# Row sums of an adjacency matrix by VectorE reductions of the loaded rows in place of a second load and ScalarE sums

### What does this kernel compute?

```python
h = relu(layernorm(x))
x = x + (adj @ (h @ W + b)) / adj.sum(-1, keepdims=True)
h = relu(layernorm(x))
q, k, v = h @ Wq.T + bq, h @ Wk.T + bk, h @ Wv.T + bv
w = adj * exp(q @ k.T)
x = x + (w / w.sum(-1, keepdims=True)) @ v
```

### Which lines change?

VectorE reduces each chunk of rows as it lies in `rows` (16 blocks of 32 rows by 128 columns a partition group, so 2,048 elements a partition) to 16 partial sums, and adds the two column halves. TensorE brings these to one row per partition with four matmuls against shifted selection matrices, a new side operation "r", whose result VectorE inverts. `nat`, its loads, `row_sums`, `sum_rows` and `turn_sums` are gone. Side operations of the first and last batch, some layer-norm work and some steps of the start move. The core of the diff:

```diff
-SIDE = {(6, 1): ("y", 1, 0), ...
+SIDE = {(5, 3): ("r", 1, 0), (13, 3): ("r", 1, 1), (6, 1): ("y", 1, 0), ...
-        (0, 2): ("h", 0, 2), (1, 1): ("h", 0, 3), ...
+        (0, 1): ("h", 0, 2), (0, 3): ("h", 0, 3), ...
+FIRST = {(0, 1): None, (0, 3): None, (1, 1): ("h", 0, 2), (1, 3): ("h", 0, 3), (2, 2): ("z", 0, 2),
+         (3, 1): ("z", 0, 3), (3, 3): ("v", 0, 4)}
+LAST = {(1, 3): None, (2, 2): ("z", 0, 2), (3, 1): ("z", 0, 3), (3, 3): ("v", 0, 4)}
-H0 = {9: (2, 0), 10: (2, 1), 11: (2, 2), ...
+H0 = {12: (2, 2), 13: (2, 3), 14: (2, 4), 0: (1, 5), 2: (1, 6), 3: (1, 7)}
+H0_AHEAD = {10: (2, 0), 11: (2, 1)}
...
             def load_rows(chunk):
                 if chunk > 1:
                     sp.wait_ge(a_t_ready, 4 * (chunk - 1))
+                    sp.wait_ge(part_ready, chunk - 1)
-            def load_nat(a, k):
...
-            def row_sums(a, k):
...
             def invert_sums(a, c):
-                ...
+                dve.wait_ge(sums_done, nth(NC, a, c))
+                dve.reciprocal(rinv0[:, :], bank_t[:, 0:QT]).then_inc(rinv0_ready, 1)
...
+            def add_rows(chunk):
+                h = chunk % 2
+                dve.wait_ge(rows_in[h], (chunk // 2 + 1) * LOAD)
+                dve.wait_ge(parts_ready, chunk // 2)
+                dve.tensor_reduce(part[:, h], rows[:, h], AXIS, ALU.add).then_inc(part_ready, 1)
+                if h:
+                    dve.wait_ge(part_ready, chunk + 1)
+                    dve.wait_ge(sums_done, chunk // 2)
+                    dve.tensor_tensor(parts[:, :], part[:, 0], part[:, 1],
+                                      ALU.add).then_inc(parts_ready, 1)
...
-                    if t == 1 and b > 0:
-                        output(b - 1, 1)
                     side_lo(side_at(b, t - 1, 3))
+                    if t == 1 and b > 0:
+                        output(b - 1, 1)
...
                         transpose_tile(n)
+                        if t % 4 == 3:
+                            add_rows(n // 4)
...
-            def sum_rows(n):
...
-            def turn_sums():
...
             def bank_free(kind, a, n):
+                if kind == "r" and n == 0:
+                    pe.wait_ge(v_lo_ready, nth(KT, a, -1))
+                elif kind == "r":
+                    pe.wait_ge(v_lo_ready, nth(KT, a, 3))
...
                 elif kind == "y" and n % 2 == 0:
-                    pe.wait_ge(v_lo_ready, nth(KT, a, 2 * n - 1))
+                    pe.wait_ge(rinv0_ready, nth(NC, a, n // 2))
...
+                if kind == "r":
+                    pe.wait_ge(pick_ready, 1)
+                    pe.wait_ge(parts_ready, nth(NC, a, n))
+                    bank_free(*op)
+                    for q in range(G):
+                        mm = pe.matmul(bank[:, 0:QT], pick[:, R * (G - 1 - q):R * (G - 1 - q) + P],
+                                       parts[:, QT * q:QT * q + QT], start=(q == 0), stop=(q == G - 1))
+                    mm.then_inc(sums_done, 1)
```

More of the change, by code:

```diff
@@ L8 @@
 ACT = mybir.ActivationFunctionType
+AXIS = mybir.AxisListType.X
 P = 128
@@ L18 @@
 HALVES = 6
-SIDE = {(6, 1): ("y", 1, 0), (6, 3): ("y", 1, 1), (8, 1): ("h", 1, 0), (8, 3): ("h", 1, 1),
+SIDE = {(5, 3): ("r", 1, 0), (13, 3): ("r", 1, 1), (6, 1): ("y", 1, 0), (6, 3): ("y", 1, 1), (8, 1): ("h", 1, 0), (8, 3): ("h", 1, 1),
         (9, 3): ("v", 1, 0), (10, 3): ("v", 1, 1), (11, 2): ("z", 1, 0), (12, 1): ("z", 1, 1),
         (12, 3): ("v", 1, 2), (13, 2): ("v", 1, 3), (14, 1): ("y", 1, 2), (14, 3): ("y", 1, 3),
[1 row of a table removed]
[1 row of a table added]
         (3, 1): ("v", 0, 4), (4, 1): ("v", 0, 5), (4, 3): ("v", 0, 6), (5, 2): ("v", 0, 7)}
-SUMS = {1: [(1, 1)], 3: [(1, 2)], 4: [(1, 3)], 6: [(1, 4), (1, 5)], 8: [(1, 6)], 10: [(1, 7)], 14: [(2, 0)]}
-H0 = {9: (2, 0), 10: (2, 1), 11: (2, 2), 12: (2, 3), 14: (2, 4), 0: (1, 5), 2: (1, 6), 3: (1, 7)}
-XB = {11: (2, 0), 13: (2, 1), 1: (1, 2), 5: (1, 3)}
+FIRST = {(0, 1): None, (0, 3): None, (1, 1): ("h", 0, 2), (1, 3): ("h", 0, 3), (2, 2): ("z", 0, 2),
[3 more added lines that the diff above has]
+H0_AHEAD = {10: (2, 0), 11: (2, 1)}
+XB = {11: (2, 0), 14: (2, 1), 1: (1, 2), 5: (1, 3)}
 X1B = {8: (1, 0), 9: (1, 1), 0: (0, 2), 2: (0, 3)}
-STATS = {3: (0, 2), 4: (2, 4), 8: (4, 6), 10: (6, 8)}
+STATS = {2: (0, 2), 4: (2, 4), 8: (4, 6), 10: (6, 8)}
 def build(nc, x, adj, w0, b0, wq, bq, wk, bk, wv, bv, out):
@@ L51, in build @@
     adj_v = adj.rearrange("b (c q k r) (h g w) -> b c h g r (q k) w", c=NC, q=G, k=QT, r=R, h=NC, g=G)
-    nat_v = adj.rearrange("b (c g k r) m -> b c k g r m", c=NC, g=G, k=QT, r=R)
     x_v = x.rearrange("b (c g k r) d -> b c g r k d", c=NC, g=G, k=QT, r=R)
@@ L67, in build @@
         rows = sb("rows", [P, 2, G * QT, W])
-        nat = sb("nat", [P, 2, N])
         a_t = sb("a_t", [P, RING, Q])
@@ L80, in build @@
         g_lo = sb("g_lo", [P, CH, Q], F32R)
-        rsum = sb("rsum", [P, KT])
         rinv0 = sb("rinv0", [P, QT])
@@ L110, in build @@
         ones = sb("ones", [P, P])
-        ones_r = sb("ones_r", [P, P], F32R)
-        sums = sb("sums", [P, Q])
+        pick = sb("pick", [P, 7 * R])
+        part = sb("part", [P, 2, G * QT])
+        parts = sb("parts", [P, G * QT])
         mhalf = sb("mhalf", [P, QT])
@@ L137, in build @@
         rows_in = [sem(f"rows_in{h}") for h in range(2)]
-        nat_in = [sem(f"nat_in{u}") for u in range(2)]
         x_got = [sem(f"x_got{c}") for c in range(NC)]
@@ L146, in build @@
         ones_ready = sem("ones_ready")
+        pick_zero = sem("pick_zero")
+        pick_ready = sem("pick_ready")
+        part_ready = sem("part_ready")
+        parts_ready = sem("parts_ready")
         sums_done = sem("sums_done")
-        sums_ready = sem("sums_ready")
-        sums_turned = sem("sums_turned")
         bprod_ready = sem("bprod_ready")
@@ L166, in build @@
         a_t_ready = sem("a_t_ready")
-        rsum_ready = sem("rsum_ready")
         exp_ready = sem("exp_ready")
@@ L212, in side_at @@
         def side_at(b, t, pos):
-            if (t, pos) not in SIDE:
+            own = FIRST if b == 0 else LAST if b == B - 1 else {}
+            place = own[(t, pos)] if (t, pos) in own else SIDE.get((t, pos))
+            if place is None:
                 return None
-            kind, later, n = SIDE[(t, pos)]
+            kind, later, n = place
             return (kind, b + later, n) if b + later < B else None
@@ L227, in side_bank @@
         def side_bank(kind, n, x):
-            if n > 0 or x >= (2 if kind in ("h", "z") else QT):
+            if n > 0 or kind == "r" or x >= (2 if kind in ("h", "z") else QT):
                 return bank_t[:, :]
@@ L259, in load_x @@
                     sp.wait_ge(stored, (2 * a + c - HALVES + 1) * LOAD)
+                elif a == 1:
+                    sp.wait_ge(bn0, QT * (c + 1))
                 elif a == 2:
@@ L289, in _ @@
                 sp.dma_start(dst, src.rearrange("(t p) d -> p t d", p=P)).then_inc(weights_in, 16)
+            load_x(1, 0)
             load_rows(2)
             load_rows(3)
-            load_nat(0, 4)
-            load_nat(0, 5)
-            load_x(1, 0)
             load_rows(4)
             load_x(1, 1)
-            load_nat(0, 6)
-            load_nat(0, 7)
             load_rows(5)
-            load_nat(1, 0)
-            load_nat(1, 1)
             load_rows(6)
-            load_nat(1, 2)
             for b in range(B):
@@ L316, in _ @@
                         store(b, 0)
[L317 to L320, removed]
             s = x_tile(B - 1, QT)
@@ L385, in _ @@
             rstd_x1(0, 0)
+            rstd_x1(0, 1)
             adj_lo(12)
-            rstd_x1(0, 1)
             adj_lo(13)
+            adj_lo(14)
             rstd_x(1, 0)
-            adj_lo(14)
+            adj_lo(15)
+            rstd_x(1, 1)
             add_b0(0, 2)
-            adj_lo(15)
             add_b0(0, 3)
-            rstd_x(1, 1)
+            adj_lo(16)
             add_bv(0, 0)
+            adj_lo(17)
             add_bv(0, 1)
-            adj_lo(16)
             add_b0(1, 0)
-            adj_lo(17)
             rstd_x1(0, 2)
+            adj_lo(18)
             rstd_x1(0, 3)
-            adj_lo(18)
-            add_b0(1, 1)
             adj_lo(19)
@@ L420, in _ @@
                         rstd_x1(b + 1, 0 if t == 6 else 2)
+                    if b == 0 and t == 0:
+                        add_b0(1, 1)
                     if t in XB and b + XB[t][0] < B:
@@ L466, in side_hi @@
             def side_hi(side):
-                if side is None or side[0] == "y":
+                if side is None or side[0] in ("y", "r"):
                     return
@@ L493, in _ @@
                 adj_hi(n)
-            adj_hi(8)
-            adj_hi(9)
             g_split(0, 0)
[L497 to L502, removed]
+            for n in range(8, 12):
+                adj_hi(n)
+            adj_hi(12)
             h1_relu(0, 0)
-            adj_hi(12)
             adj_hi(13)
@@ L510, in _ @@
             adj_hi(15)
```

(98 more changed lines are left out.)

### Where does the old version spend its time?

How to read it: one execution, slowest core, us unless ns; L and a number is a source line. 1 busy time by engine, 2 the same in 40 slices (tenths; PEclk the granted TensorE clock), 3 DMA queues, 4 the chain that set the end, 5 groups by cost and what they waited for, 6 DMA issues and landing times.

```text
span 745.9 us, 12418 instructions
## 1 busy us (share of the span) xinstructions
PE 709.6 (95%) x4216; PEld 626.7 (84%) x4216; DVE 455.2 (61%) x1125; ACT 474.4 (64%) x858; POOL 462.6 (62%) x423
## 2 busy tenths in 40 slices
PE   2987999999999999999999999999999999999997
PEld 2876898888989888898988989888888989888797
DVE  5577567665676657675676657667567654735332
ACT  5546776667666677666676766757666577745342
POOL 4756766575666657657675666756667565654343
PEclk9989999999999999999999999999999999999999
DMA  9963666354552575515663347534554245200111
GB/s 250 216 146 80 142 142 170 84 113 116 145 137 57 127 166 135 134 33 142 142 170 86 84 108 160 142 74 113 151 147 120 59 115 117 81 5 1 28 29 29
DMA packets 99582, 83.92 MB, mean 113 GB/s; under 512 B 8640, under 2 KB 91840, under 8 KB 99520
## 3 DMA queue, kind: packets, MB, share of 16 engines
q1 hardware_dynamic: 96512, 81.30, 44.8%
q10 hardware_dynamic: 3008, 1.84, 0.9%
HBM read 74.71 MB, written 8.39 MB: 111 GB/s over the span
## 4 chain that ended last, share of the span: by engine, by line
PE 78%; DVE 10%; ACT 6%; issue 4%; DMA 1%; POOL 0%; ACTq 0%; DVEq 0%
PE att L795 7%; PE att L793 7%; PE att L794 7%; PE bank_s L793 6%; PE bank_s L795 6%; PE bank_s L794 6%; PE agg L793 6%; PE agg L794 6%; PE agg L795 6%; PE bank_t L793 6%; PE bank_t L795 5%; PE bank_t L794 5%; DVE a_t L594 2%; DVE pf L772 2%; ACT bank_s L537 1%
## 5 line engine op out<-in xcount | busy, mean ns | idle before, releaser
L412 POOL TENSOR_TENSOR lo<-pf,hi 128x512 fp32r<-128x512 f32 x128 | 165.6, 1294 | 204.8 <-ACT hi L546 204.8
L349 POOL TENSOR_TENSOR lo<-a_t,hi 128x512 fp32r<-128x512 f32 x128 | 165.7, 1295 | 17.2 <-ACT hi L450 16.0
L772 DVE TENSOR_TENSOR pf<-bank_s,a_t 128x512 f32<-128x512 f32 x118 | 81.4, 690 | 105.4 <-ACT bank_s L537 105.1
L793 PE MATMUL att<-v_hi,hi 128*128 128x258 f32 x512 | 144.9, 283 | 0.0
L795 PE MATMUL att<-v_hi,lo 128*128 128x258 f32 x512 | 144.6, 282 | 0.0
L794 PE MATMUL att<-v_lo,hi 128*128 128x256 f32 x512 | 144.3, 282 | 0.0
L537 ACT ACTIVATE bank_s<-bank_s,gk 128x512 f32<-128x512 f32 x118 | 77.9, 660 | 96.8 <-PE bank_s L795 95.8
L546 ACT ACTIVATE hi<-pf 128x512 fp32r<-128x512 f32 x128 | 80.8, 631 | 71.5 <-DVE pf L772 70.8
L793 PE MATMUL agg<-hi,h_hi 128*128 128x512 f32 x256 | 103.9, 406 | 3.6 <-POOL lo L349 3.6
L450 ACT ACTIVATE hi<-a_t 128x512 fp32r<-128x512 f32 x128 | 80.8, 632 | 34.3 <-DVE a_t L594 13.2
L795 PE MATMUL agg<-hi,h_lo 128*128 128x512 f32 x256 | 102.3, 400 | 0.0
(11 more groups left out here) (152 smaller groups left out, 1425.8 us busy)
## 6 DMA issues: line engine op xcount, KB each, us to landing
rows<-in_adj_dram SPq DMA_DIRECT2D x124, 256.0 KB, 4.7
nat<-in_adj_dram SPq DMA_DIRECT2D x240, 128.0 KB, 2.7
xs<-in_x_dram SPq DMA_DIRECT2D x60, 128.0 KB, 4.7
out_dram<-xs SPq DMA_DIRECT2D x60, 128.0 KB, 2.3
rows<-in_adj_dram ACTq DMA_DIRECT2D x4, 256.0 KB, 8.7
xs<-in_x_dram ACTq DMA_DIRECT2D x4, 128.0 KB, 5.0
xs<-in_L_gnn_W_dram SPq DMA_DIRECT2D x1, 256.0 KB, 6.4
xs<-in_L_gnn_Wq_w_dram SPq DMA_DIRECT2D x1, 256.0 KB, 6.0
```

Source lines behind the costliest of these rows:

```text
L349: pool.tensor_tensor(lo[:, adj_buf(n)], a_t[:, n % RING], hi[:, adj_buf(n)], ALU.subtract).then_inc(a_lo_ready, 1)
L412: pool.tensor_tensor(lo[:, w], pf[:, t % 2], hi[:, w], ALU.subtract).then_inc(p_lo_ready, 1)
L772: dve.tensor_tensor(pf[:, t % 2], score_bank(b, t), a_t[:, (TILES * b + t) % RING], ALU.mult).then_inc(p_ready, 1)
L793: pe.matmul(dst, l_hi, r_hi, start=start, stop=False)
```

### How long did it take before?

| | |
|---|---|
| time, median of 3 | 746.45 us |
| profiled execution: time, span | 747.71 us, 745.9 us |
| PE busy | 709.6 us (95%) |
| DVE busy | 455.2 us (61%) |
| ACT busy | 474.4 us (64%) |
| POOL busy | 462.6 us (62%) |
| HBM read, written | 74.71 MB, 8.39 MB |
| chain that ended last, PE's share | 78% |

### What happened to the run time?

Change in run time: +4.6%.

The changed kernel takes 781.84 us (median) against 746.63 us: ratio 1.0458, 95% interval 1.0421 to 1.0495. The forecast was 764 us, range 750 to 773. One execution of it ran with every matmul of 512 columns at a pitch of 0.44 us or more, 1,435.35 us in all; the median counts it, the ratio does not, and the rows here come from a repeat of the same kernel: 779.56 us, span 777.7 us.

The account below looks back on a forecast made before the run. TensorE was taken to bound the kernel where most of the change acts. 746.5 + 12 (small matmuls) + 11 (bank waits) - 2 (start) = 767 us, taken as 764 for fewer stalls in a batch's second half; range 750 to 773.

Parts of the forecast that it names:

- Direction: Whole kernel: slower by over 0.3%, chance 0.85; within 0.3%, 0.06; faster by over 0.3%, 0.09.
- The small matmuls: Four small float32 matmuls per r step on TensorE, about 0.85 us a step, 14 steps in the batches' loop: +12 us.
- The wait for the shared PSUM bank: Loop r steps behind attention matmuls wait until VectorE has read the bank: about 1 us new idling each, +11 us.
- The discount for the second half of a batch: In the loop, r steps may stall less in a batch's second half, so 764 us was taken instead of 767.
- The clock: Mid-kernel stretch of 86 us: TensorE taken as busy 84.48 us at full clock; no term for a lower clock.
- VectorE has room: In the loop, four reductions a batch, 2 to 3 us each, about 10 us on 55, should end before they are needed.
- The freed ScalarE and the second load shorten nothing in the loop: Mid-kernel, TensorE is the bound, so sums taken from ScalarE and the adjacency's second load gone save nothing there.
- its way to a faster kernel: Bank_t waits shrink, r hides in 1.5 us idling a batch, start keeps 4.5 us: 742 us; faster by over 0.3%, 0.09.
- The start: 16 row-sum matmuls go, -4.5 us on TensorE; five reductions enter VectorE's chain and second loads wait: net -2 us.

### Why was the prediction wrong?

Direction and main mechanism were right, the size was not: 781.84 us lies above the range of 750 to 773. The main cause of the loss are the 14 new "r" steps in the batches' loop, in which TensorE brings the partial sums to one row per partition with four small matmuls: with these left out alone the kernel took 739.03 us, 42.8 us less. Each brings two costs that were foreseen and a third that wasn't.

- **The small matmuls** were put at 0.85 us a step, 12 us in all. They took 0.89 us, 12.5 us in all: right.
- **The wait for the shared PSUM bank**, which VectorE must have read before an r step may write it, was put at 1 us a step, 11 us in all. The profile shows 1.02 us of idling in 13 of the 14 steps and 0.50 in the last; by the pitch of the matmuls around it that is 1.18 and 0.66 us, 16 us in all. The discount for the second half of a batch, with which 767 became 764, had no ground: the wait was as long there.
- **The clock** had no term in the sum, and of the costs this is the step that failed most. Seven of the 14 steps ended with TensorE's granted clock at 1.2 GHz in place of 2.4 for a while: the pitch of 512-column matmuls went from 0.23 to 0.43 us, at about 1.6 us a time, so 11 us. With the wait taken away (by moving the operation that fills the bank ahead of it one place earlier) the kernel took 760.90 us; with the wait kept but one matmul in place of four, 761.77 us; in both the clock was 1.00 from 120 to 660 us. So it was the idling and the eight short instructions of the four matmuls together, 2.07 us in which TensorE had next to nothing to multiply. The Trainium skill, "TensorE: Matmul & The Clock Gate", section "What's actually happening", says that the array is held at half its clock unless activity releases it; the trace agrees, with the fall right behind the r step and never in the loop of the kernel without r steps.
- **VectorE has room** for the reductions, the prediction said, and 2 to 3 us each was right (2.24). The room was not: with the reductions cut to a sixteenth in the kernel without those steps, 10.6 us went. At the start they stand in a chain that VectorE sets (4.9 us), and in the loop they cost about 0.75 us a batch: one of them, ahead of the subtraction that frees the bank, makes TensorE wait 0.4 us. A mean of 55 us busy in 86 hid both.
- **The freed ScalarE and the second load shorten nothing in the loop**, it said. With the r steps of the loop left out and the reductions cut to a sixteenth the kernel took 728.42 us, some 18 us less than before: the first output came 6.7 us earlier and a batch took 86.1 us in place of 87.85. The two old waits for the bank, 1.5 us a batch, are gone. The forecast counted their going only in its way to a faster kernel. Whether it is the emptier ScalarE, the moved operations or the smaller DMA load that took them away was not tried.
- **The start** was put at -2 us, as 4.5 us gained less what five reductions cost. With the loop's r steps left out the first output came 1.8 us earlier than before, so the balance was right; its halves were not, as 6.7 us were gained and 4.9 lost. (In the changed kernel it came 1.3 us later, with the loop's first r step, 2.07 us, ahead of it.)

That what was taken away gained 18 us and the reductions cost 10.6 was not foreseen. The two errors, which hold the halves of the start, cancelled in part, by luck: together they are -7 us, where the forecast had -2.

The sum with measured terms: 746.6 - 18 + 10.6 + 12.5 + 16 + 11 = 779 us, against 779.56 us in the profiled execution and a median of 781.84. The last three terms make 39.5 of the 42.8 us that the r steps cost. What is missing to the median isn't settled; the mean clock of the timed executions was between 0.970 and 0.982, so the number of low stretches probably differs from one to the next.

### What carries over to other kernels?

On an engine that is 98% busy (84.48 of 86 us here), a small operation costs its place as well as its work: ask what must be read out before it can start, and put the operation that fills its bank a place earlier (here that gave back 21 us with no change to the work). Where TensorE is the bound, add up idling and tiny matmuls that stand next to each other, since together they can also cost the clock behind them. And read an engine's room from what stands in front of what is waited for, not from its busy share.

### What did the hardware show that was not expected?

An idle time of 1.02 us followed by eight short matmul instructions (0.89 us) was followed by the lower clock in seven of 13 cases, and in six of 13 with the reductions cut to a sixteenth. The same idle time followed by one such matmul (two instructions), in 13 cases, and the same eight instructions without it, in 14 cases, were never followed by it. What decides between the halves is not shown. Nor does an idle time of one length always do the same: one of 1.87 us in the first batch, ahead of another operation, was followed by the lower clock in those two kernels (the one with a single small matmul in each r step and the one with the operation moved) and not in the changed one. A VectorE reduction of 2,048 float32 elements a partition took 2.24 us, and one of 128 about 0.25 us.
